# Gating the heads ahead of y's scale, and moving parts of the first layer's scaling between VectorE and GpSimd, in an audio transformer kernel

**Profiler page.** How to read it: one execution, slowest core, us unless ns; L and a number is a source line. 1 busy time by engine, 2 the same in 40 slices (tenths; PEclk the granted TensorE clock), 3 DMA queues, 4 the chain that set the end, 5 groups by cost and what they waited for, 6 DMA issues and landing times.

```text
span 655.6 us, 11418 instructions
## 1 busy us (share of the span) xinstructions
PE 488.8 (75%) x3655; PEld 393.5 (60%) x3656; DVE 366.4 (56%) x873; ACT 322.0 (49%) x716; POOL 177.0 (27%) x225
## 2 busy tenths in 40 slices
PE   5953332377888889888888889785641799999994
PEld 1422222264667767766766667574631688999994
DVE  3378995644558878878888787545337111111110
ACT  2564664344555666666666676552110344443440
POOL 1010000211133243243243243223111243344441
PEclk9995555575769989999999999998565699999998
DMA  8300000000000000000000000247706322100000
GB/s 224 131 2 0 0 0 0 0 1 1 0 2 1 9 8 15 10 3 14 14 0 14 14 1 15 92 211 303 300 16 233 126 66 69 47 15 1 0 0 0
DMA packets 8042, 32.10 MB, mean 49 GB/s; under 512 B 2747, under 2 KB 5361, under 8 KB 6766
## 3 DMA queue, kind: packets, MB, share of 16 engines
q1 hardware_dynamic: 4878, 27.62, 12.0%
q0 software_dynamic: 3136, 4.13, 2.3%
HBM read 31.14 MB, written 5.68 MB: 56 GB/s over the span
## 4 chain that ended last, share of the span: by engine, by line
PE 37%; DVE 22%; issue 18%; POOL 11%; ACT 5%; DMA 3%; DVEq 1%; POOLq 0%; ACTq 0%; SPq 0%
PE bank L760 8%; PE bank L744 6%; POOL small L1420 5%; PE bank L749 4%; POOL heads_mem L1479 3%; DVE rowmax L1242 3%; PE bank L457 3%; POOL heads_mem L1473 2%; ACT big L777 2%; PE bank L536 2%; DVE mean L1264 2%; DMA w_mem<-rows_dram,slot_i 2%; PE bank L611 2%; PE bank L601 2%; DVE factor L1282 1%
## 5 line engine op out<-in xcount | busy, mean ns | idle before, releaser
L777 ACT ACTIVATE big<-bank 125x500 f32<-125x500 f32 (+10 forms) x223 | 104.9, 514 | 163.7 <-PE bank L633 37.1
L1420 POOL TENSOR_TENSOR small<-small,cst 125x1 f32<-125x1 f32 (+1 forms) x52 | 38.3, 737 | 169.7 <-DVE small L1180 73.5
L1407 DVE SCALAR_TENSOR_TENSOR w_mem<-bank,w_mem 128x192 f32<-128x192 f32 x28 | 11.7, 418 | 105.1 <-PE bank L760 105.1
L760 PE MATMUL bank<-big,w_mem 128*128 x336 | 61.8, 334 | 0.0
L992 ACT ACTIVATE w_mem<-bank 128x384 f32<-128x384 f32 x56 | 24.4, 488 | 75.1 <-PE bank L749 75.0
L760 PEld LDWEIGHTS bank<-big,w_mem 128*128 128x128 f32 x336 | 53.9, 190 | 3.3
L1498 POOL DMA_INDIRECT w_mem<-rows_dram,slot_i x28 | 28.9, 1034 | 77.4 <-DVE w_mem L1407 65.3
L536 PE MATMUL bank<-big,w_mem 128*128 128x125 f32 x312 | 44.5, 307 | 6.6 <-ACT big L777 6.6
L536 PEld LDWEIGHTS bank<-big,w_mem 128*128 128x128 f32 x312 | 42.0, 219 | 10.1 <-ACT big L777 10.1
L611 PE MATMUL bank<-big 125*125 125x65 f32 x312 | 41.6, 297 | 8.3 <-ACT big L777 8.3
L611 PEld LDWEIGHTS bank<-big 125*125 125x125 f32 x312 | 40.1, 211 | 10.4 <-issue 10.4
(11 more groups left out here) (260 smaller groups left out, 995.2 us busy)
## 6 DMA issues: line engine op xcount, KB each, us to landing
big<-in_experts SPq DMA_DIRECT2D x8, 2304.0 KB, 10.0
rows_dram<-row SPq DMA_DIRECT2D x13, 219.7 KB
w_mem<-in_w_qkv SPq DMA_DIRECT2D x1, 1728.0 KB, 13.5
big<-in_w_in SPq DMA_DIRECT2D x1, 768.0 KB, 8.3
big<-in_frames SPq DMA_DIRECT2D x4, 156.2 KB
cst<-in_consts SPq DMA_DIRECT2D x1, 597.5 KB, 4.9
wo<-in_w_out SPq DMA_DIRECT2D x1, 576.0 KB, 14.0
w_mem<-rows_dram,slot_i POOLq DMA_INDIRECT x28, 2.1
```

The costliest lines, as they stand in the source:

```text
L760: mm = pe.matmul(bank[5 + p % 2][:, 0:DIM], hidT[p % 2][:, at * SLOTS:(at + 1) * SLOTS], big[:, bass.ds(own + (FF + REST + f * DIM), DIM)] ...
L777: return act.activation(out_, in_, ACT.Copy)
L1420: g.tensor_tensor(small[0:ROWS, a + n:a + 2 * n], small[0:ROWS, a:a + n], C("minus_half", ROWS)[:, 0:n], ALU.pow)\
```

**Timings so far.**

- median of 3 runs: 653.53 us (651.68 to 656.46)
- the profiled execution: 657.39 us, span 655.6 us, mean granted clock 0.851
- busy over the span: TensorE 488.8 us (75%), VectorE 366.4 (56%), ScalarE 322.0 (49%), GpSimd 177.0 (27%)
- 70 to 90 us (scores loop): VectorE busy 18.68 of 20 us, ScalarE 11.75, TensorE 7.81, GpSimd 0.00; granted clock 0.50
- 250 to 300 us (main loop): TensorE busy 43.26 of 50 us, VectorE 40.38, ScalarE 33.46, GpSimd 17.52; granted clock 1.00

**Computes.**

```python
x = layernorm(h)                                   # h: tokens x 192, from the log-mel front end
q, k, v = heads(x @ ternary(w_qkv).T)               # first layer: 12 heads of 16
u = lambda a: a / (sum(abs(a), -1) + 1e-5)          # l1norm of each head
quant = lambda a: (round(clip(a / s(a), -1, 1)), s(a))   # s = mean(abs(a)) over all tokens and heads, + 1e-5
attn = quant(u(q)) @ quant(u(k)).T * scale
h += quant(attn) @ quant(u(v))                      # with the scales s multiplied back
# feed-forward: two products with ternary weights, 8-bit activations
xq = quant8(rmsnorm(layernorm(h)) * g_in)
up, gate = split(xq @ ternary(w_in).T)
h += quant8(rmsnorm(silu(gate) * up) * g_out) @ ternary(w_out).T
# second layer: 12 heads of 64
p = softmax(q1 @ k1.T / 8);  product = p @ v1
lp = log_probs(product, mean and variance of product over the heads)   # one factor for each row and head
h += (lp * product) @ w_out1 + b_out
# switch layer: 16 experts, each token goes to the best one; rest as in a usual mixture of experts
```

**Change tried.**

- Front end: the fused projection's weights are multiplied ahead of the last mel product, and copied ahead of the last logarithm. TensorE gets seven matmuls whose output nobody reads. The sums over the feed-forward weights move from ScalarE to VectorE, ahead of the tiles; the rounding of these weights leaves the scores loop and goes ahead of it.
- First layer's scales: instead of all 13 tiles at once, the work is done for tiles 0 to 5, 6 to 11 and 12 apart. GpSimd takes the products with the row scales and the powers, VectorE keeps the reciprocals; the mean is now taken over the reciprocals.
- Scores loop: GpSimd takes the product of a tile with its scales (units) and the clip of the values (values); VectorE keeps the rounding and the clip of queries and keys.
- Main loop: VectorE's stage silu is split, and its second half (y_gain) comes behind inverse_variance; quantise_y comes behind gate_heads. TensorE turns the gated heads right behind the scores, and ffn_out goes behind pv1. ScalarE copies outT ahead of yqT, and takes the two rounding operations of quantise (round_x, behind softmax_exp). router_max needs one operation less. The list of GpSimd's stages is as before.

```diff
+L1_GROUPS = ((0, 6), (6, 12), (12, 13))
...
+            def unread(n):
+                for _ in range(n):
+                    pe.matmul(bank[3][:, 0:256], logmel[:, 0:128], logmel[:, 0:256], start=True, stop=True)
...
-            pe.wait_ge(sem("wq0_ternary"), 1)
+            pe.wait_ge(sem("weights"), 3)
             for half in range(2):
                 for c in range(2):
                     mm = pe.matmul(bank[5 + half][0:AUG, 0:288], w_centT[:, c, :],
                                    wq0[:, c, half * 288:(half + 1) * 288], start=(c == 0), stop=(c == 1))
-                mm.then_inc(sem("w_fused_mm"), 1)
+                mm.then_inc(sem("weights_mm"), 1)
+            mel(3)
             pe.wait_ge(sem("w_all"), 3)
...
             pipeline(pe, [(ffn_in, 2), (x2_turn, 3), (qk1, 3), (normed_turn, 6),
-                          (probs_turn, 4), (router_mm, 6), (scores1, 3), (pv0, 1),
-                          (yq_turn, 2), (gated_turn, 5), (ffn_out, 2), (pv1, 4), (project1, 5),
+                          (probs_turn, 4), (router_mm, 6), (scores1, 3), (gated_turn, 5),
+                          (pv0, 1), (yq_turn, 2), (pv1, 4), (ffn_out, 2), (project1, 5),
                           (xq_turn, 1), (v1, 3)], NT)
...
-            act.wait_ge(sem("in_ffn"), 32)
-            act.activation(win16[:, :, :], win_raw, ACT.Abs, accum_out=COLSUM[0:KC, 1:2])\
-                .then_inc(sem("colsum"), 1)
-            act.activation(wout16[:, :, :], wout_raw, ACT.Abs, accum_out=COLSUM[:, 2:3])\
-                .then_inc(sem("colsum"), 1)
+            act.wait_ge(sem("ffn_scales"), 1)
+            act.activation(win_raw, win_raw, ACT.Copy, scale=R_W[0:KC, 0:1], bias=ROUND)\
+                .then_inc(sem("w_rounded"), 1)
+            act.activation(wout_raw, wout_raw, ACT.Copy, scale=R_W[:, 1:2], bias=ROUND)\
+                .then_inc(sem("w_rounded"), 1)
+            act.wait_ge(sem("w_rounded"), 1)
+            act.activation(win16[:, :, :], win_raw, ACT.Copy, bias=-ROUND).then_inc(sem("w_whole"), 1)
+            act.wait_ge(sem("w_rounded"), 2)
+            act.activation(wout16[:, :, :], wout_raw, ACT.Copy, bias=-ROUND).then_inc(sem("w_whole"), 1)
...
+            def round_x(t):
+                act.wait_ge(sem("x_scale"), t + 1)
+                act.activation(xz, xz, ACT.Copy, scale=small[0:ROWS, 10:11], bias=ROUND)\
+                    .then_inc(sem("x_rounded"), 1)
+                act.wait_ge(sem("x_rounded"), t + 1)
+                at_least(act, sem("xq_turned"), t)
+                act.activation(xq, xz, ACT.Copy, bias=-ROUND).then_inc(sem("xq"), 1)
...
             pipeline(act, [(x2T_copy, 3), (gate_sigmoid, 2), (scale_row, 6), (dev_square, 5),
                           (y_square, 2), (qkT1_copy, 3), (nT_copy, 6), (log_var, 5),
-                          (probsT_copy, 4), (round_y, 2), (yqT_copy, 2), (outT_copy, 5), (softmax_exp, 3),
-                          (router_exp, 6), (xqT_copy, 1), (vx_copy, 3)], NT)
+                          (probsT_copy, 4), (round_y, 2), (outT_copy, 5), (yqT_copy, 2), (softmax_exp, 3),
+                          (round_x, 1), (router_exp, 6), (xqT_copy, 1), (vx_copy, 3)], NT)
...
+            def spread(k):
+                lo, hi = L1_GROUPS[k]
+                v.wait_ge(sem("moments"), hi)
+                v.tensor_scalar(var0[:, lo:hi], moments[:, lo:hi, 1], 1e-5, None, ALU.add)\
+                    .then_inc(sem("var0"), 1)
+            def invert(k):
+                v.wait_ge(sem("l1_scaled"), k + 1)
+                v.reciprocal(groups(l1inv, k), groups(l1unit, k)).then_inc(sem("l1_inv"), 1)
             for t in range(NT):
                 v.wait_ge(sem("h0"), t + 1)
...
+                if t == 5:
+                    spread(0)
+                if t == 8:
+                    invert(0)
+                if t == 11:
+                    spread(1)
+            spread(2)
+            v.wait_ge(sem("weights_mm"), 6)
...
             v.reciprocal(R_W[:, 0:2], scal[:, 1:3]).then_inc(sem("ffn_scales"), 1)
+            v.wait_ge(sem("l1sum"), NT)
+            link(v.tensor_scalar(groups(l1sum.rearrange("p t n -> p (t n)"), 2),
+                                 groups(l1sum.rearrange("p t n -> p (t n)"), 2),
+                                 S_W[0:ROWS, :], None, ALU.mult))
+            invert(1)
+            v.wait_ge(sem("l1_inv"), 2)
+            by_kind = l1inv.rearrange("p (t g n) -> p g t n", t=NT, g=3)
+            v.tensor_reduce(PART1[0:ROWS, :], by_kind[:, :, 0:NT - 1, :], AX.XY, ALU.add)\
+                .then_inc(sem("l1_parts"), 1)
+            v.wait_ge(sem("rstd0"), 3)
+            v.tensor_scalar(groups(l1unit, 2), l1sum[:, NT - 1, :], rstd0[:, NT - 1:NT], 1e-5,
+                            ALU.mult, ALU.add).then_inc(sem("l1_scaled"), 1)
+            invert(2)
+            v.wait_ge(sem("l1_inv"), 3)
+            v.tensor_reduce(PART2[0:ROWS, :], by_kind[:, :, NT - 1, :], AX.X, ALU.add)\
+                .then_inc(sem("l1_parts"), 1)
+            v.wait_ge(sem("weights_mm"), 7)
+            link(v.tensor_scalar(S_QKV, bank[7][:, 8:11], -1e-5 / (TOKENS * DIM), 1.0 / D0 + 1e-5,
+                                 ALU.mult, ALU.add))
+            link(v.reciprocal(R_QKV, S_QKV))
+            v.wait_ge(sem("l1_pool"), 9)
+            for lo, hi in ((0, 1), (1, NT)):
+                v.tensor_tensor(
+                    l1unit.rearrange("p (t g n) -> p t g n", t=NT, g=3)[:, lo:hi],
+                    l1ratio.rearrange("p (t g n) -> p t g n", t=NT, g=3)[:, lo:hi],
+                    R_QKV[0:ROWS, :].unsqueeze(1).unsqueeze(3).to_broadcast([ROWS, hi - lo, 3, HEADS]),
+                    ALU.mult).then_inc(sem("l1_unit"), 1)
...
             def ternary(t):
-                link = chain(v, "ternary_step", t, 2)
-                link(v.tensor_tensor(
-                    unit.rearrange("p (g d) -> p g d", d=D0),
-                    tile_of(qkv, t).rearrange("p (g d) -> p g d", d=D0),
-                    tile_of(unit3, t).unsqueeze(2).to_broadcast([ROWS, 3 * HEADS, D0]), ALU.mult))
-                link(v.tensor_scalar(whole, unit, ROUND, ROUND, ALU.add, ALU.subtract))
+                v.wait_ge(sem("unit"), t + 1)
+                at_least(v, sem("values16"), t)
+                at_least(v, sem("qk_ternary"), t)
+                v.tensor_scalar(whole, unit, ROUND, ROUND, ALU.add, ALU.subtract).then_inc(sem("whole"), 1)
+                v.wait_ge(sem("whole"), t + 1)
                 at_least(v, sem("qk_turned"), t)
                 v.tensor_scalar(qk_pad.rearrange("p (g w) -> p g w", w=32)[:, :, 0:D0],
                                 whole[:, 0:2 * DIM].rearrange("p (g d) -> p g d", d=D0),
                                 1.0, -1.0, ALU.min, ALU.max).then_inc(sem("qk_ternary"), 1)
-                v.tensor_scalar(tile_of(v16, t), whole[:, 2 * DIM:3 * DIM], 1.0, -1.0,
-                                ALU.min, ALU.max).then_inc(sem("values16"), 1)
...
                 rsqrt("quant", t)
                 link(v.tensor_scalar(s(8), s(5), s(27), 1e-5, ALU.mult, ALU.max))
                 link(v.reciprocal(s(9), s(8)))
-                link(v.tensor_scalar(s(10), s(9), s(27), 127.0, ALU.mult, ALU.mult))
-                link(v.tensor_scalar(xz, xz, s(10), ROUND, ALU.mult, ALU.add))
-                at_least(v, sem("xq_turned"), t)
-                v.tensor_scalar(xq, xz, ROUND, None, ALU.subtract).then_inc(sem("xq"), 1)
+                v.tensor_scalar(s(10), s(9), s(27), 127.0, ALU.mult, ALU.mult).then_inc(sem("x_scale"), 1)
             def silu(t):
-                s = lambda a: small[0:ROWS, a:a + 1]
-                link = chain(v, "y_step", t, 3, own=1)
                 v.wait_ge(sem("up"), t + 1)
                 v.tensor_tensor(ug, bank[4][0:ROWS, :], yz, ALU.mult).then_inc(sem("hidden_read"), 1)
                 v.wait_ge(sem("hidden_read"), t + 1)
                 v.wait_ge(sem("egate"), t + 1)
                 v.tensor_tensor(ug, ug, egate, ALU.mult).then_inc(sem("y"), 1)
+            def y_gain(t):
+                s = lambda a: small[0:ROWS, a:a + 1]
+                link = chain(v, "y_step", t, 3, own=1)
                 v.wait_ge(sem("y"), t + 1)
                 link(v.tensor_tensor(yz, ug, goutb[:, :], ALU.mult))
                 v.tensor_reduce(s(14), yz, AX.X, ALU.max, apply_absolute_value=True)\
...
-            pipeline(v, [(silu, 2), (variance, 5), (quantise_y, 2), (inverse_variance, 5),
-                          (router_max, 6), (gate_heads, 5), (row_max, 3), (add_attn0, 1), (quantise, 1),
+            pipeline(v, [(silu, 2), (variance, 5), (inverse_variance, 5), (y_gain, 2),
+                          (router_max, 6), (gate_heads, 5), (quantise_y, 2), (row_max, 3), (add_attn0, 1), (quantise, 1),
                           (router_prob, 6), (product, 4), (first_shift, 0),
                           (add_ffn_norm, 2), (first_signs, 0), (mean_heads, 4),
                           (add_attn1_norm, 5)], NT)
...
+            def scales(k):
```

(102 more changed lines are left out.)

61 lines of the change are left out of this document (19 added, 42 removed).

**Forecast.** The prediction took VectorE's chain, the scores loop's GpSimd ring and VectorE's order in the main loop as limits: 653.5 - 5 - 9 + 27 = 666 us, range 643 to 678.

**Outcome.** New time over old: 1.036, so slower.

The changed kernel takes 678.83 us in the median of four runs (673.99 to 686.70), the kernel before 655.0 us (651.68 to 663.03). The ratio is 1.036, with an interval of 1.029 to 1.043: slower by 3.6%. The ratio is of the fast runs alone; the run of 686.70 us was a slow one. The profiled execution has a span of 673.8 us and a mean granted clock of 0.804, against 655.6 us and 0.851 before.

The account below looks back on a forecast made before the run.

Parts of the forecast that it names:

- The start of the scores, 5 us less: Ahead of the scores, VectorE's chain from last moments to first rounding sets the start; shortening it and starting the projection sooner saves 5 us.
- The scores loop, 9 us less: In the scores loop, moving the scales product and values' clip off VectorE saves 9 us over 11 to 13 tiles.
- a ring of GpSimd's product and VectorE's rounding: In the scores loop, GpSimd's slower product and the rounding wait on each other, giving some 2.7 us for a tile.
- The idle slot ahead of the gating isn't filled by y_gain: Main loop: GpSimd takes y's power ahead of its scaling, so the scaling waits for y_gain and gate_heads starts 0.3 us later.
- The order's price of 2.8 us a step: Main loop: later gate_heads, quantise_y ahead of row_max and ScalarE's order delaying router_prob lengthen a step by about 2.8 us.
- router_prob's wait as the last link: Main loop: round_x, 0.9 us, ahead of router_exp makes VectorE wait at router_prob ahead of product, closing the 2.8 us step loss.
- the main loop's 27 us: Main loop: about 2.8 us a step makes 23 us over 8 full steps, plus 4 us for partial ones: 27 us more.

**Why the prediction was right in its direction and too small in its size.**

**Outcome and main cause.** The kernel went from 655.0 to 678.83 us; 666 us had been forecast, with a range that ended at 678. The main cause is the main loop's new order: with that alone undone, and the early stages changed, the kernel took 633.47 us. So the early stages gave some 20 us and the main loop took 45. The early stages gave 6 us more than forecast, which by luck hid a third of the loop's miss of 18 us. A step of the loop went from 24.19 to 29.0 us (the mean of 28.46 and 29.55): some 1.8 us are the order itself, and 3.0 us come from TensorE's clock, which in this order falls to 1.2 GHz for about 10 us of every full step but the first. Shown by: eight unread matmuls in TensorE's wait for the gated heads brought the kernel to 657.18 us, and gave steps of 25.96 us where the clock stayed at 2.4 GHz. With the old main loop put back, one step of nine had such a fall as well, and took 27.86 us beside 24.16: there the fall alone costs 3.7 us.

**The start of the scores, 5 us less: right way, too small.** The first rounding moved from 56.99 to 48.13 us, 8.9 us. Of this, 3.6 us lie in the front end (last moments at 39.78 instead of 43.42 us), which had been put at one microsecond: the first statistics of a tile moved by 4.0 us (26.16 to 22.13 us), the mel products taking little over half as long as before. The chain behind the moments got 5.2 us shorter, where some 4 had been forecast.

**The scores loop, 9 us less: right in size, not in its limit.** The prediction took a ring of GpSimd's product and VectorE's rounding as the limit, 2.7 us a tile; the masks start 2.64 us apart instead of 3.60. But GpSimd's product takes 1.16 us and not 1.4, GpSimd waits 1.0 us in each tile for the rounding, and VectorE waits only for TensorE's scores, 0.15 us ahead of each mask. The limit is still VectorE, which is busy for 2.45 of 2.65 us of a tile, so the number came out near by luck. Between the first rounding and the last mask 10.5 us were gained; the forecast's own 0.9 us over 11 to 13 tiles would be 10 to 12 us rather than 9.

**The idle slot ahead of the gating isn't filled by y_gain: right, and it is the largest lever.** GpSimd takes y's power ahead of the scaling of the heads, so the scaling stays behind VectorE's y_gain, as forecast. The trace shows it: VectorE waits 2.28 us for the scaling (1.64 before). With the scaling put ahead of that power this wait was 0.51 us and the kernel took 646.33 us, 32 us less than the change.

**The order's price of 2.8 us a step: too large.** In a step at full clock, which the run with the unread matmuls has, it is 1.77 us (25.96 instead of 24.19). From router_prob to the start of the next gating it is 0.14 us less, where the gating was to be 0.3 us later; quantise_y ahead of row_max costs 0.7 us, near the 0.6 forecast; the softmax starts 0.56 us after its maximum instead of 0.10, where a whole microsecond was forecast (at the low clock, in the kernel as it ran, it is 1.03); round_x lets router_prob start 1.05 us after the softmax instead of 0.32.

**router_prob's wait as the last link: right at full clock, wrong in the kernel as it ran.** The forecast let VectorE wait here for the router's exponent, which ScalarE takes only behind round_x, and closed the step with it. In the step at full clock the values' product is done 1.65 us before router_prob lets VectorE go on, and TensorE then waits 0.57 us for VectorE's product. In the kernel as it ran the wait is there too (2.04 us), but with the router's exponent put ahead of round_x it fell to 1.30 us and the kernel took 680.15 us, no less; VectorE then waited 0.91 us for the values' product. At 1.2 GHz the path goes through TensorE: values' product (5.27 us instead of 2.80), output of the feed-forward, projection (3.17 instead of 2.17), and then the second layer's values, which start 13.9 us after the gating instead of 9.0.

**The step that failed: the main loop's 27 us left TensorE's clock out.** The forecast of 2.8 us a step took all matmuls at the durations of the profile before, where the clock was 1.00 in seven of nine full steps and 0.96 and 0.97 in the other two; a fall of the clock was no term of its sum. In the changed kernel eight of the nine full steps are at 0.82 or 0.83, the values' product takes 5.27 us instead of 2.80, and a step takes 4.8 us more. The measured 45 us replace the 27.

**What stays open.** What in this order lets the clock fall isn't shown. It is not the one long wait alone: with the first layer's values' product put back ahead of the gated heads' turn, TensorE's wait was split into 1.04 and 0.76 us, the clock fell as before, and the kernel took 679.03 us. With GpSimd's scaling put ahead of y's power, which gave 646.33 us, a step at full clock takes 24.45 us, only 0.3 us more than with the old loop, but the clock still falls in eight of the nine full steps, and some 13 us to the old loop remain; which of the other moves they belong to wasn't tried.

**What to carry to other kernels.**

When a change lets a nearly full TensorE wait longer, price its matmuls at both clock levels, and read the granted clock step by step instead of its mean: here a step that the order makes 1.8 us longer became 4.8 us longer. A wait that is on the path at one clock level can be off it at the other, as router_prob's was. When a stage is moved to fill another engine's wait, look at that engine's own list as well: the slot is filled only if what it waits for doesn't queue behind the moved stage.

**What the runs showed of the hardware.**

The clock can fall in each step of a loop without one long pause. In the kernel with the first layer's values' product put back ahead of the gated heads' turn, no pause of TensorE in the steps from 257 to 344 us was longer than 1.13 us, and the clock was at 0.50 for some 10 us of each. The Trainium skill, page "TensorE: Matmul & The Clock Gate", section "A second HAM failure mode: psum-queue depth-cycling", tells of a kernel in which short idle times between groups of matmuls let the clock swing between its two levels. The trace agrees, with these pauses of 0.20 to 1.13 us beside it.

The granted clock at the very start of a profile can't be taken at its word. Both kernels show 1.00 between 14 and 18 us. Yet a mel product (two instructions) takes, in the kernel before:

```profile
...
15.43 1.55 PE L423 MATMUL bank<-big 102*40 102x400 f32 x2
...
```

and in the changed one, behind seven unread matmuls and a stretch that is recorded at 0.50 (10 to 12 us):

```profile
...
17.30 0.87 PE L436 MATMUL bank<-big 102*40 102x400 f32 x2
...
```

The same product takes 1.55 us in the one and 0.87 us in the other, so the first ran slow though 1.00 is recorded. That the seven unread matmuls made the difference is likely, but they weren't tried alone.
